# Six layers of local attention on eight cores: the last three blocks as units of one block, the first block in one layer only

## What was changed

The tokens are grouped anew. Tiles now hold the blocks 1 to 16 (4 tiles x 4 quads = 16 units in each layer). The blocks 17, 18 and 19 are three units of one block each, whose four quads lie on the four quarters of the partitions. Block 0, of the halo, is one such unit in layer 1 only. A layer has 19 units, the first one 20. In a unit of one block the projections are four f32 matmuls of 32 columns of x each, for queries and keys (512 columns moved) as for values (256), in place of the split product and of one matmul. The laying of its values is two DMAs with rows of 130 numbers in place of one with rows of 520. Each layer has seven rotary tables instead of five. The sum by Wo and the feed forward of the last chunk are 96 tokens wide instead of 128. The feed forward takes one slot less (the third gating and the down projection move up), the weights have two buffers, some buffers share memory, and the slots of loads, roundings and of the end are placed anew.

```diff
+TILES = 4
+TILE_AT = WIN
+ENDS = (17, 18, 19)
+def all_groups():
+    groups = []
+    for l in range(DEPTH):
+        for whole, b, units, summed_here in ([(False, 0, 1, False)] if l == 0 else []) + [
+                (True, 1 + t * WINDOWS, QUADS, True) for t in range(TILES)] + [(False, ENDS[0], len(ENDS), True)]:
+            first = groups[-1].first + groups[-1].units if groups else 0
+            done = sum(g.sums >= 0 for g in groups)
+            groups.append(Group(l, whole, b, units, first, done if summed_here else -1))
+    return groups
...
-    ("straighten", (4, 7, 11)), ("transpose", (5, 8, 11)), ("stats", (7, 8, 12)), ("sum", (8, 8, 12)))}
+    ("straighten", (1, 7, 10)), ("transpose", (2, 8, 10)), ("stats", (3, 8, 11)), ("sum", (4, 8, 11)))}
...
-        ROUND_SLOTS = (2, 5, 6, 9, 12, 13, 14, 17)
-        SPLIT_SLOTS = (6, 6, 6, 10, 14, 15, 18, 18)
-        TABLE_SLOTS = (10, 12, 13, 14, 17)
+        ROUND_SLOTS = (4, 5, 6, 8, 10, 12, 14, 15)
+        SPLIT_SLOTS = (6, 6, 7, 10, 12, 14, 16, 17)
+        TABLE_SLOTS = (7, 9, 10, 12, 13, 14, 17)
...
-        LOCAL = [range(0, 1), range(1, TILES)]
+        LOCAL = [range(0, 2), range(2, OWN)]
...
+            def by_quad(u, dst, weights):
+                g, _, j = parts(u)
+                at = WIN + (g.block + j) * WIN
+                for quad in range(QUADS):
+                    last = pe.matmul(dst[quad * WIN:(quad + 1) * WIN], X[:, at:at + WIN], weights[:, quad],
+                                     start=True, stop=True)
+                return last
...
             def project(u):
-                split_product(QK_PS[u % 2], u // QUADS, l, j).then_inc(proj_done, 1)
+                if g.whole:
...
+                    split_product(u, QK_PS[u % 2]).then_inc(proj_done, 1)
+                else:
...
+                    if g.layer > 0 and j == 0:
+                        pe.wait_ge(x_ready, g.layer * NCH)
+                    by_quad(u, QK_PS[u % 2], wqk[:, g.layer % 2].rearrange("p q a n -> p (q a n)")).then_inc(proj_done, 1)
...
             def project_v(u, n):
-                pe.matmul(VP_PS[:, 0:QC], X[:, WIN + t * P:WIN + (t + 1) * P], wv[:, l % 2, j],
-                          start=True, stop=True).then_inc(v_done, 1)
+                if g.whole:
+                    columns, _ = group_columns(g)
+                    last = pe.matmul(VP_PS[:, 0:QC], X[:, columns], wv[:, g.layer % 2, j], start=True, stop=True)
+                else:
+                    last = by_quad(u, VP_PS[:, 0:QC], wv[:, g.layer % 2])
+                last.then_inc(v_done, 1)
...
             def sum_units(g, n):
-                        last = pe.matmul(Y_PS, wo[:, l % 2, 2 * j + c, :],
-                                         oT[:, (g * QUADS + j) % OT_RING, c * P:c * P + P],
+                        if g.whole:
+                            t = TILES * l + g.sums % SUMS
+                            heads, total = oT[:, (t * QUADS + j) % OT_RING, c * P:c * P + P], Y_PS
+                        else:
+                            at = c * P + j * WIN
+                            heads, total = end_oT[:, :, at:at + WIN], Y_PS[:, 0:END_TOKENS].rearrange("p (m k) -> p m k", k=WIN)
+                        last = pe.matmul(total, wo[:, l % 2, 2 * j + c, :], heads,
...
             def lay_values(u):
+                if g.whole:
+                    keys = bass.AP(tensor=v_dram.tensor, offset=j * quad + g.block * VC,
+                                   ap=[[BLOCKS * VC, GK], [VC, 2], [1, WINDOWS * VC]])
+                    sp.dma_start(vs[:, u % V_RING].rearrange("p w c d -> p (w c d)"), keys).then_inc(done, 16)
+                else:
+                    for own in range(2):
+                        keys = bass.AP(tensor=v_dram.tensor, offset=(g.block + j + own) * VC,
+                                       ap=[[BLOCKS * VC, GK], [quad, QUADS], [1, VC]])
+                        sp.dma_start(vs[own::2, u % V_RING].rearrange("p w c d -> p w (c d)"), keys).then_inc(done, 16)
...
             # DVE, per slot
-                if (f := chunk(n, 4)) is not None:
-                    gated(f, 2)
...
                     gated(f, 1)
-                if (f := chunk(n, 5)) is not None:
+                    gated(f, 2)
+                if (f := chunk(n, 4)) is not None:
                     residual(f)
```

More of the change, by code:

```diff
@@ L47 @@
 QC = QH * DH
-UL = TILES * QUADS
-UNITS = DEPTH * UL
-WINDOWS = P // WIN
 GK = 2 * WIN
 VC = 2 * (DH + 1)
-BLOCKS = 1 + TILES * WINDOWS
+TILES = 4
+TILE_AT = WIN
+ENDS = (17, 18, 19)
+END_AT, END_TOKENS = ENDS[0] * WIN, len(ENDS) * WIN
+OWN = TILES + 1
+SEQ_BLOCKS = L // WIN
+BLOCKS = 1 + SEQ_BLOCKS
+class Group(NamedTuple):
+    layer: int
+    whole: bool
+    block: int
+    units: int
+    first: int
+    sums: int
+def all_groups():
[7 more added lines that the diff above has]
+    return groups
+GROUPS = all_groups()
+GROUP_OF = [i for i, g in enumerate(GROUPS) for _ in range(g.units)]
+UNITS = len(GROUP_OF)
+FIRST = [next(g.first for g in GROUPS if g.layer == l) for l in range(DEPTH)] + [UNITS]
+SUMMED = [g for g in GROUPS if g.sums >= 0]
+SUMS = TILES + 1
 LATE_SUMS = (0, 2, 4)
@@ L71, in sum_slot @@
 def sum_slot(g):
-    return (g + 1) * QUADS - 1 + OT_LAG + (2 if g % TILES in LATE_SUMS and g < DEPTH * TILES - 1 else 0)
-SUMMED_AT = {sum_slot(g): g for g in range(DEPTH * TILES)}
+    return g.first + g.units - 1 + OT_LAG + (2 if g.sums % SUMS in LATE_SUMS and g.sums < len(SUMMED) - 1 else 0)
+SUMMED_AT = {sum_slot(g): g for g in SUMMED}
 def summed(n):
@@ L139, in kernel_program, with within @@
         ident = sb("ident", [P, P])
-        block = sb("block", [P, 2, P])
         half_neg = sb("half_neg", [P, 2 * QH])
         seam = sb("seam", [P, 1])
[L145 to L149, removed]
+        scores = sb("scores", [P, SCORE_RING, QH, GK])
+        probs = sb("probs", [P, PROB_RING, QH, GK])
+        pT = sb("pT", [P, PT_RING, 2, P])
+        def within(memory, at, n):
+            return memory[:, at:at + n]
+        scores_memory = scores[:].rearrange("p r h k -> p (r h k)")
+        probs_memory = probs[:].rearrange("p r h k -> p (r h k)")
+        wkv_sb, bkv_sb = within(scores_memory, 0, 2 * D), within(scores_memory, 2 * D, 2 * D)
+        wq_sb, wout_sb, bo_sb = (within(probs_memory, i * D, D) for i in range(3))
+        block = pT[:, 0]
         cols = sb("cols", [P, 3])
         xn = sb("xn", [P, ALL_TILES, D])
-        scaled = sb("scaled", [P, TILES, D])
+        scaled = sb("scaled", [P, OWN, D])
         xnT = sb("xnT", [P, S])
@@ L228, in kernel_program @@
         x_in = sems("x_in_first x_in_second")
-        wqk_in = [sem(f"wqk_in_quad{j}") for j in range(QUADS)]
+        wqk_in = [[sem(f"wqk_in_{side}_quad{j}") for j in range(QUADS)] for side in ("even", "odd")]
         wv_in = sems("wv_in_even wv_in_odd")
@@ L261, in laid, with in_layer @@
         def laid(u):
-            return v_laid[u % V_RING], (u // V_RING + 1) * 16
+            return v_laid[u % V_RING], sum(16 * (1 if parts(v)[0].whole else 2) for v in range(u % V_RING, u + 1, V_RING))
         NKV, NCONST, NFFN = 4, 8, 3
-        NSET = 7
+        NSET = 8
         WARM_UP = 10
-        WV_AT, SCALES_AT, WO_AT, QUADS_AT, FEED_FORWARD_AT = 3, 5, 9, (8, 11, 16, 19), (13, 14, 15)
+        WV_AT, SCALES_AT, WO_AT, QUADS_AT, FEED_FORWARD_AT = 5, 2, 9, (1, 3, 6, 10), (13, 14, 15)
         PIECES = QUADS * 2
-        ROUND_SLOTS = (2, 5, 6, 9, 12, 13, 14, 17)
-        SPLIT_SLOTS = (6, 6, 6, 10, 14, 15, 18, 18)
-        TABLE_SLOTS = (10, 12, 13, 14, 17)
+        ROUND_SLOTS = (4, 5, 6, 8, 10, 12, 14, 15)
+        SPLIT_SLOTS = (6, 6, 7, 10, 12, 14, 16, 17)
+        TABLE_SLOTS = (7, 9, 10, 12, 13, 14, 17)
+        def in_layer(n):
+            l = GROUPS[GROUP_OF[n]].layer
+            return l, n - FIRST[l]
         def pieces(n, slots):
-            return [divmod(i, 2) for i, slot in enumerate(slots) if slot == n % UL]
+            return [divmod(i, 2) for i, slot in enumerate(slots) if slot == in_layer(n)[1]]
         def wait(eng, semaphore, count):
@@ L288, in parts, with tables_through, result_tiles, result_ps @@
         def parts(u):
-            return u // UL, u % UL // QUADS, u % QUADS
+            i = GROUP_OF[u]
+            return GROUPS[i], i, u - GROUPS[i].first
+        def tables_through(l):
+            return (l + 1) * (TILES + len(ENDS)) + 1 if l >= 0 else 0
+        def result_tiles(c):
+            return [0] if CHUNKS[c][0] == TILES else [1 + t for t in CHUNKS[c]]
+        def result_ps(c, i):
+            at = i - result_tiles(c)[0]
+            return END_PS[c][:, at * D:(at + 1) * D]
+        def key_at(block):
+            return (block - 1) % K_RING * WIN
+        def group_columns(g):
+            c, n = WIN + g.block * WIN, (g.units * WIN, P)[g.whole]
+            return slice(c, c + n), n
+        def cast_of(g):
+            return TILES * g.layer + g.sums % SUMS
+        def cast_in(n):
```

(154 more changed lines are left out.)

280 lines of the change are left out of this document (151 added, 129 removed).

## The program it belongs to

```python
# x: (4, 1024, 128); 6 layers, 16 heads of 64, window 32
x = x + layernorm(linear_attention(layernorm(x)))
z = layernorm(x)
for i in range(6):
    z = attn_layer(shift_tokens(z), Wqkv[i], ...) + z   # qkv, l2norm, rotary, blocks of 32 queries against
                                                        # their own and the previous block of keys, Wo
    z = ffn_layer(shift_tokens(z), ...) + z             # layernorm, 128 -> 2*341, gelu gate, -> 128
x = x + layernorm(z)
```

## Baseline

| what | before |
|---|---|
| median of 3 runs | 655.32 us (655.1 to 655.43) |
| the profiled execution | 657.69 us, span of its slowest core 655.6 us |
| spans of the cores | 647.4 to 655.6 us |
| busy: PE / DVE / ACT / POOL | 570.0 / 544.6 / 397.5 / 470.5 us |
| chain that ended last | PE 58%, DVE 19%, issue 11% |

### Profiler output for the unedited kernel

One profiled execution on the slowest core, in us unless ns is written; L12 is line 12 of the kernel. 1 busy time (PEld: TensorE's weight loads), 2 busy tenths in 40 slices (PEclk: granted clock), 3 DMA queues, 4 the chain that ended last, 5 costly groups with the idle time before them and its releaser, 6 DMA issues.

```text
span 655.6 us, 30501 instructions; the slowest of 8 cores (647.4 to 655.6 us)
## 1 busy us (share of the span) xinstructions
PE 570.0 (87%) x12120; PEld 453.4 (69%) x12120; DVE 544.6 (83%) x1589; ACT 397.5 (61%) x1088; POOL 470.5 (72%) x482
## 2 busy tenths in 40 slices
PE   5747689999999999889999999999998999999963
PEld 4525567777777777667777777777786777787752
DVE  3688788998898989789999888989988988988634
ACT  1315557667667667466667758567757575847541
POOL 1339978787878877868787978787978786878401
PEclk8767999999999999899999999999998999999986
DMA  6525566554665545655444454344354344334300
GB/s 182 154 75 92 116 133 132 113 100 116 103 129 125 116 98 115 84 124 139 108 101 113 119 133 114 104 111 117 89 126 107 85 95 92 86 82 94 94 2 20
DMA packets 67003, 69.51 MB, mean 106 GB/s; under 512 B 5424, under 2 KB 46640, under 8 KB 66864
## 3 DMA queue, kind: packets, MB, share of 16 engines
q1 hardware_dynamic: 66864, 67.56, 45.4%
HBM read 51.11 MB, written 16.44 MB: 103 GB/s over the span
## 4 chain that ended last, share of the span: by engine, by line
PE 58%; DVE 19%; issue 11%; POOL 1%; ACT 1%; DVEq 0%; POOLq 0%; ACTq 0%
PE bank L1025 10%; PE bank L1186 9%; PE bank L1055 6%; PE bank L1149 6%; PE bank L1161 5%; PE bank L1172 5%; PE bank L1120 5%; PE bank L1102 4%; PE bank L1142 3%; DVE rot_memory L653 3%; DVE sumsq L667 2%; PE bank L1111 2%; DVE o_sb L634 2%; PE bank L1076 1%; DVE scores L619 1%
## 5 line engine op out<-in xcount | busy, mean ns | idle before, releaser
L767 POOL TENSOR_TENSOR rnorm<-floored,half_neg 128x8 f32<-128x8 f32 x120 | 196.9, 1641 | 82.2 <-DVE floored L672 81.6
L894 ACT ACTIVATE square<-bank 128x512 f32<-128x512 f32 x120 | 71.1, 593 | 167.5 <-PE bank L1025 167.5
L785 POOL TENSOR_TENSOR rot_memory<-rot_memory,rnorm 128x512 f32<-128x512 f32 x120 | 125.2, 1044 | 13.8
L1025 PE MATMUL bank<-wqk_hi,xw 128*128 128x512 f32 x240 | 110.0, 459 | 12.1 <-DVE rot_memory L662 4.2
L653 DVE TENSOR_TENSOR rot_memory<-bank,tables 128x512 f32<-128x512 f32 x120 | 82.2, 685 | 15.7 <-ACT square L894 11.5
L776 POOL TENSOR_TENSOR rot_memory<-rot_memory 128x256 f32<-128x256 f32 x120 | 87.6, 730 | 0.0
L1149 PE MATMUL bank<-k_sb,q_sb 64*32 64x64 f32 x3840 | 83.6, 238 | 0.7 <-issue 0.7
L667 DVE TENSOR_REDUCE sumsq<-square 128x8 f32<-128x512 f32 x120 | 81.1, 676 | 0.0
L1172 PE MATMUL bank<-ident,o_sb 128*128 128x128 f32 x240 | 48.8, 285 | 37.1 <-DVE o_sb L634 22.3
L1120 PE MATMUL bank<-ident,rot_memory 128*128 128x128 f32 x480 | 73.7, 277 | 1.2 <-POOL rot_memory L785 1.2
L1102 PE MATMUL bank<-wv,X 128*128 128x256 f32 x240 | 73.5, 389 | 0.0
(11 more groups left out here) (115 smaller groups left out, 1256.9 us busy)
## 6 DMA issues: line engine op xcount, KB each, us to landing
vs_memory<-v_by_token SPq DMA_DIRECT2D x120, 260.0 KB, 4.3
v_by_token<-raw SPq DMA_DIRECT2D x240, 65.0 KB
wqk<-in_Wqk SPq DMA_DIRECT2D x24, 256.0 KB, 5.2
wv<-in_Wv SPq DMA_DIRECT2D x6, 512.0 KB, 6.5
wo<-in_Wo SPq DMA_DIRECT2D x6, 512.0 KB, 6.1
w<-in_W SPq DMA_DIRECT2D x6, 341.0 KB, 4.8
w<-in_W SPq DMA_DIRECT2D x6, 192.0 KB, 3.9
scales<-in_qk_scale SPq DMA_DIRECT2D x6, 128.0 KB, 6.8
```

The costliest lines, as they stand in the source:

```text
L767: pool.tensor_tensor(rnorm[:, u % NORM_RING, :], floored[:, r], half_neg[:, 0:2 * QH], ALU.pow).then_inc(rnorm_done, 1)
L785: pool.tensor_tensor(rot[:, r, 0], rot[:, r, 0], rnorm[:, u % NORM_RING, :, None].broadcast_to([P, 2 * QH, DH]), ALU.mult).then_inc(scaled ...
L1025: last = pe.matmul(dst, xw[:, g % 2, part, :], w[:, l % 2, j].rearrange("p a n -> p (a n)"), start=(i == 0), stop=(i == 2))
```

## Forecast, written ahead of the run

PE and DVE were taken as nearly full, with the chain mostly over PE. Terms: -21.5 (units) - 5 (last sum and chunk) - 2 (end) + 3 (tables) + 9 (projections) = -16.5 us, so about 638 us, range 622 to 654.

## Timing with the edit

New time over old: 0.966, so faster.

| what | after |
|---|---|
| median | 632.74 us |
| ratio to before | 0.966, 95% interval 0.9622 to 0.9697 |
| the profiled execution | 633.74 us, span of its slowest core 631.8 us |
| spans of the cores | 620.5 to 631.8 us |

What follows compares the result with a forecast made beforehand.

Steps and rivals of the forecast that it cites:

- PE and DVE are both nearly full, and the chain runs mostly over PE: In the layers: both engines are nearly full and the chain of waits runs mostly over PE; a layer takes 100.0 us.
- A unit less is worth 4.3 us, 21.5 in all: Five layers lose a unit, each worth 3.6 to 5.0 us, taken as 4.3: -21.5 us.
- Three split matmuls become four f32 ones that partly overlap, +0.6 us a unit: Projections of 16 one-block units: +0.6 us each for queries, keys and values together, +9 us, if the four matmuls partly overlap.
- The strongest way to slower: One-block projections run one after another: +5.8 us in 16 units, about +90 us busy, part hidden, near 700 us; slower 0.12.
- The inference from the sums over keys: 3840 records of 224 ns done in 62.2 us, 16 ns each, suggest that matmuls on different array columns overlap.
- The narrower last sum and chunk, -5 us: Last sum by Wo shrinks by a quarter of 1.98 us, -0.5 us in six layers; with the last feed-forward chunk, -5 us.
- Two more tables in each of five layers, +3 us: Added rotary tables cost DVE 0.42 us each, +4 us at most, counted as 3.
- The end, -2 us, and the prologue, even: The end, one slot shorter, gives -2 us; the prologue stays about even.

## Review

### Why the prediction was right, point by point

The forecast was 638 us in a range of 622 to 654; the kernel takes 632.74 us, 0.966 of before. The main cause of the gain is the one forecast: five units are gone. With block 0 put back into all six layers, so that 120 units run in the new form, the kernel took 0.9976 of before, which makes the five units worth 20.7 us of the 22.5, give or take 3.5.

- **PE and DVE are both nearly full, and the chain runs mostly over PE: right.** 72.2 us of PE work added to the new kernel's projections came out as 64 to 69 us; making each rotary table twice, 20.7 us of records on DVE, cost 10.2.
- **A unit less is worth 4.3 us, 21.5 in all: right.** The runs say 4.1 each, give or take 0.7. The bounds were read as 3.6 us (a bare slot) and 5.0 us (a layer of 100.0 us by 20). The upper one was poorly read: that layer belonged to the slowest core and held a stop of PE of 3.05 us and a stretch at a granted clock of 0.50; over the cores a layer has a median of 95.2 to 96.7 us, 4.8 for each of 20 units. What goes lies between that and a bare slot of 3.7 us: slot by slot the layers differ by 3.6 us, which fits a unit that takes a bare slot with it and leaves the sums and the feed forward, but the interval is too wide to settle it.
- **Three split matmuls become four f32 ones that partly overlap, +0.6 us a unit: right in kind and near enough in size, but miscounted.** There are 19 such units, not 16: three in each of six layers, and block 0 in the first. The overlap is nearly full: the eight records of the four f32 matmuls, of 651 ns each, take 0.99 us in the chain, 0.09 more than the split product, and the values 0.57, 0.14 more. That is 4.4 us in 19 units. The transposes behind them cost more too, 0.59 where they took 0.44 (queries and keys) and 0.37 where they took 0.22 (probabilities), 2.9 us each in 19 units, as far as PE doesn't wait there anyway. So 4 to 10 us where 9 were counted, by the chain; no run took this term alone.
- **The strongest way to slower, the four one after another, near 700 us: it didn't happen, and its time was right by luck.** With the four made to fill all columns of the array in 18 units, they took 3.63 and 1.73 us and the kernel 703.75 us in its one execution. Queries, keys and values together are thus 4.0 us dearer than a whole tile's 0.90 and 0.43, not 5.8, some 72 us in 18 units where 90 were counted in 16; but nearly all of it shows as time, where only a part was expected to. The inference from the sums over keys (3840 records of 224 ns in 62.2 us, on tiles of 64 x 32), that different columns of the array work side by side, carried over to matmuls of 512 columns. The Trainium skill says the same in "TensorEngine Tiling (Array Packing)", Tiling Modes: 128 x 32 is four independent tiles. The trace agrees, with 3.63 / 0.99 = 3.7 times.
- **The narrower last sum and chunk, -5 us: the step that failed, in its larger part.** The sum was to give 0.5 us in each of six layers, 3 in all, and gave 0.3: over 96 columns it takes 2.0 us where that over 128 takes 2.05. Its 16 weight loads are the same and alone keep their path busy for 1.87 us of it (that they set the time is read from this, and no run tried it). Of the last chunk, the up and down projections sum to 16.6 us busy where they were 18.6. So some 2 us of PE's time came of both; no run took them alone. The Trainium skill's "TensorE: Matmul & The Clock Gate", LDWEIGHTS (loading the stationary operand), has the load's time go by the columns of the stationary operand, and not by its rows. The trace agrees in part: the sum's loads of 128 columns take 192 ns with 96 columns moving as with 128, and loads of 32 columns 110 ns. But the transposes' loads, of 128 columns as well, take 143 ns, so here the columns alone don't set it.
- **Two more tables in each of five layers, +3 us: about right.** Making all 43 tables twice, 20.7 us of DVE work, cost 10.2 us, so ten tables of 0.46 us cost some 2.3 (1.4 to 3.3 by the interval).
- **The feed forward one slot shorter was given no term: missed.** Put into the kernel before by itself it took 0.9913 of before, -5.7 us, about 1 us in each layer. This is what the forecast lacked, and the narrower sums are what it had too much of.
- **The end, -2 us, and the prologue, even: right and nearly so.** From the last rotation to the end 45.3 became 43.2 us; up to the first rotation 40.0 became 41.9. The first part has two tiles of tokens instead of one there; that this is the reason was not tried.

The terms as now read, -20.7 for the units, -5.7 for the feed forward, -2 for the chunk, -2.1 for the end, +2.3 for the tables, +4 to +10 for the projections and +1.9 for the prologue, sum to -22 to -16 us, where -22.5 was measured. The forecast of -16.5 fell 6 us short, and that it came so near is in part luck: it left out the feed forward's 5.7, counted 2.7 too much for the sums and nothing for the prologue's 1.9, and these errors partly cancel. Of the terms, only the units' is measured in the new kernel; all the rest together, in the new form with 120 units, is -1.6 us against before (-4.1 to +0.9 by the interval), so no single one of the small terms is settled by the sum. Whether the shorter feed forward is worth 5.7 us in the new arrangement too was not tried: there the next layer's first tile is read one slot earlier, so it can't be taken out alone.

### What to carry to other kernels

Price a removed unit of a pipeline between a slot in which nothing else runs (3.7 us here) and the stage's time divided by its units (4.8); what belongs to the stage stays, and here the unit was worth 4.1, give or take 0.7. Before splitting a matmul into narrow ones, look in the trace whether narrow tiles on different columns overlap; here that was the difference between 633 and 704 us. A narrower moving side bought little here, where each matmul has its own full weight load: 2.0 us where it was 2.05.

### What the hardware showed that was not expected

- Four f32 matmuls of 128 x 32 with 512 columns each start 7 ns apart (308.311, 308.317, 308.324 and 308.331 us in the trace after), each 0.617 us long, and their second records follow together 0.45 us later: the eight records take 1.07 us.
- Added DVE records of 20.7 us came out as half, added PE work of 72.2 us as 64 to 69: with both engines over 80% busy, neither is a free place.
- The mean granted clock differs from core to core of one execution: from 40 to 130 us it was 0.76 and 0.77 on the first two cores of the run with block 0 in each layer, and 0.86 to 0.93 on the others. There, and in the runs with the four projections one after another and with each table twice, the slowest core was the one with the lowest mean clock; in the other three profiled executions it was not.
